# RWKV tail and layer norms by tiles of 128 tokens, ffn token mixes on VectorE, new call order

## The diff under test

The work behind the recurrence (head norm, output projection, second layer norm, ffn) goes by tiles of 128 tokens, and each tile m of a group has its own pair of banks (`of_bank`: bank 3 and 1 for m = 0, bank 2 and 0 for m = 1). The first two layer norms take their statistics and inverse roots by tile as well. The ffn mixes xk and xr are computed on VectorE (`shift2`, `mixk`, `mixr`), the products use the unsplit weights, and GpSimd's `ffnfold` is gone. All five call lists are in a new order. Of the lists, the diff below shows the parts of TensorE's and VectorE's with the tail, and GpSimd's; the other tail functions are cut into tiles in the same way as those shown.

```diff
+        def of_tile(ap, m):
+
+            return two(ap)[:, :, m * P:(m + 1) * P]
+
+        def seqs_of_tile(ap, c, m):
+            return ap[:, c * NB + 2 * m:c * NB + 2 * m + 2, :]
+
+        def of_bank(t, k, m):
+
+            return t["bank"][k - m][:, 0:E]
...
+            def varg(i, m):
+                if m == 1:
+                    pe.wait_ge(S["s"], HS * (i + 1))
+                pe.wait_ge(S["sqg"], 2 * i + m + 1)
+                pe.wait_ge(S["att"], 2 * i + 2)
+                mm(of_bank(T[i], 1, m), C["mean8"], tile(T[i]["sq2"], m)).then_inc(S["varg_mm"], 1)
...
-            def fkmm(i):
-
-                pe.wait_ge(S["xn2"], 2 * (i + 1))
-                pe.wait_ge(S["row2"], i + 1)
-                pe.wait_ge(S["fkg"], 1)
-                xn = T[i]["xn2"][:, :]
-                for m in range(2):
+            def fkmm(i, m):
+
+                pe.wait_ge(S["xk"], 4 * i + 2 * m + 2)
+                for f in range(2):
                     for c in range(2):
-                        mm(two(T[i]["bank"][2][:, :])[:, m, :], Wc("fk", c, m * P), now_half(xn, c), c == 0, False)
-                    for c in range(2):
-                        last = mm(two(T[i]["bank"][2][:, :])[:, m, :], fkf[:, c * E + m * P:c * E + (m + 1) * P],
-                                  before_half(xn, c), False, c == 1)
+                        last = mm(of_bank(T[i], 3, m)[:, f * P:(f + 1) * P], Wc("fk", c, f * P),
+                                  tile(T[i]["xk"], m)[:, c * P:(c + 1) * P], c == 0, c == 1)
                 last.then_inc(S["fk_mm"], 1)
 
-            def frmm(i):
-
-                pe.wait_ge(S["xn2"], 2 * (i + 1))
-                pe.wait_ge(S["row2"], i + 1)
-                pe.wait_ge(S["frg"], 1)
-                xn = T[i]["xn2"][:, :]
-                for m in range(2):
-                    for c in range(2):
-                        for h in range(2):
-                            mm(tile(T[i]["bank"][0][64 * h:64 * h + 64, :], m), now_half(xn, c)[:, 2 * m + h, :],
-                               W["fr"].rearrange("p (c n) -> p c n", c=2)[:, c, :], c == 0, False)
-                    for c in range(2):
-                        for h in range(2):
-                            last = mm(tile(T[i]["bank"][0][64 * h:64 * h + 64, :], m), before_half(xn, c)[:, 2 * m + h, :],
-                                      frf[:, c * E:(c + 1) * E], False, c == 1)
+            def frmm(i, m):
+
+                pe.wait_ge(S["xr"], 4 * i + 2 * m + 2)
+                for c in range(2):
+                    last = mm(of_bank(T[i], 1, m), tile(T[i]["xr"], m)[:, c * P:(c + 1) * P],
+                              W["fr"].rearrange("p (c n) -> p c n", c=2)[:, c, :], c == 0, c == 1)
...
+            def spread(i, m, k, after, src, done, both_done):
+
+                dve.wait_ge(S[after], 2 * i + m + 1)
+                v.bn_stats(stats(T[i], k, m), tile(src, m)).then_inc(S[done], 1)
+                dve.wait_ge(S[done], 2 * i + m + 1)
+                v.bn_aggr(moments(T[i], k)[:, 2 * m:2 * m + 2], stats(T[i], k, m)).then_inc(S[both_done], 1)
...
             def normal(i, k, m, src, rstd_done, dst, done):
-                dve.wait_ge(S[rstd_done], 2 * (i + 1))
+                dve.wait_ge(S[rstd_done], 4 * i + 2 * m + 2)
...
+            def gate(i, m):
+                dve.wait_ge(S["rstdg"], 4 * i + 2 * m + 2)
+                dve.wait_ge(S["xhg"], 2 * i + m + 1)
+                y = tile(T[i]["xhg"], m)
+                v.tensor_tensor(y, y, tile(T[i]["rstd2"], m), ALU.mult).then_inc(S["yg0"], 1)
+                dve.wait_ge(S["yg0"], 2 * i + m + 1)
+                v.tensor_tensor(two(y), two(y), of_tile(T[i]["ggb"], m), ALU.add).then_inc(S["yg"], 1)
...
             def res2(i, m):
                 dve.wait_ge(S["wo1_mm"], 2 * i + m + 1)
-                v.tensor_tensor(tile(T[i]["x2"], m), T[i]["bank"][2 + m][:, 0:E], tile(T[i]["x0"][:, :], m), ALU.add)\
+                v.tensor_tensor(tile(T[i]["x2"], m), of_bank(T[i], 3, m), tile(T[i]["x0"][:, :], m), ALU.add)\
                     .then_inc(S["x2"], 1)
 
+            def shift2(i, m):
+                dve.wait_ge(S["xn2"], 4 * i + 2 * m + 2)
+                dve.wait_ge(S["row2"], i + 1)
+                xn = T[i]["xn2"][:, :].rearrange("p (c b t) -> p c b t", c=2, b=NB)[:, :, 2 * m:2 * m + 2, :]
+                v.tensor_tensor(tile(T[i]["sx2"], m).rearrange("p (c b t) -> p c b t", c=2, b=2), xn[:, :, :, 0:L],
+                                xn[:, :, :, 1:L + 1], ALU.subtract).then_inc(S["sx2"], 1)
+
+            def ffn_mix(i, m, vec, dst, done):
+                dve.wait_ge(S["sx2"], 2 * i + m + 1)
+                for c in range(2):
+                    part = slice(c * P, (c + 1) * P)
+                    v.scalar_tensor_tensor(seqs(tile(dst, m)[:, part]), seqs(tile(T[i]["sx2"], m)[:, part]), V(vec, c),
+                                           seqs_of_tile(now(T[i]["xn2"][:, :]), c, m), ALU.mult, ALU.add)\
+                        .then_inc(S[done], 1)
+
+            def mixk(i, m):
+                ffn_mix(i, m, "fmk", T[i]["xk"], "xk")
+
+            def mixr(i, m):
+                ffn_mix(i, m, "fmr", T[i]["xr"], "xr")
...
+            def rsqrt_of(i, m, n, k, after, done):
+
+                rstd = rstds(T[i], n)[:, m:m + 1]
+                rsqrt(2 * i + m, after, 2 * i + m + 1, moments(T[i], n)[:, 2 * m + 1:2 * m + 2], k, rstd, rstd, done)
...
+            def xn2f(i, m):
+                act.wait_ge(S["tr2_mm"], 2 * i + m + 1)
+                for c in range(2):
+                    s.activation(seqs_of_tile(now(T[i]["xn2"][:, :]), c, m), seqs(of_bank(T[i], 1, m)[:, c * P:(c + 1) * P]),
+                                 ACT.Identity, bias=V("ln2b", c), scale=V("ln2w", c)).then_inc(S["xn2"], 1)
...
+            def kkf(i, m):
+                n = 2 * i + m
+                krelu = tile(T[i]["krelu"], m)
+                act.wait_ge(S["fk_mm"], n + 1)
+                s.activation(krelu, of_bank(T[i], 3, m), ACT.Relu).then_inc(S["krelu"], 1)
+                act.wait_ge(S["krelu"], n + 1)
+                s.activation(krelu, krelu, ACT.Square).then_inc(S["kk"], 1)
+
+            def rexp(i, m):
+                act.wait_ge(S["fr_mm"], 2 * i + m + 1)
+                s.activation(tile(T[i]["rr"], m), of_bank(T[i], 1, m), ACT.Exp, scale=-1.0).then_inc(S["re"], 1)
...
-            def ffnfold(k):
-                pool.wait_ge(S["w1b_in"], 16)
-                fold(W["fk"], "fk", fkf, "fmk", "fkf", "fkg")
-                fold(W["fr"], "fr", frf, "fmr", "frf", "frg")
...
-            acc(0, 0); gmm(1); vrep(1, 2); centerb(0); acc(0, 1); centerg(0); vrep(1, 3); varg(0); wo1(0, 0)
-            rukmm(1); wo1(0, 1); acc(1, 0); acc(1, 1); centerb(1); centerg(1); tr2(0, 0); tr2(0, 1); varg(1)
-            fkmm(0); wo1(1, 0); wo1(1, 1); frmm(0); tr2(1, 0); tr2(1, 1); fvmm(0); fkmm(1); frmm(1); fvmm(1)
...
+            vrep(0, 3); dec1(1); rukmm(0); k1mm(1); r1mm(1); dec2(1); vrep(1, 0); gmm(1); vrep(1, 1); acc(0, 0)
+            acc(0, 1); centerb(0, 0); centerb(0, 1); centerg(0, 0); varg(0, 0); vrep(1, 2); centerg(0, 1)
+            vrep(1, 3); rukmm(1); varg(0, 1); wo1(0, 0); centerb(1, 0); centerb(1, 1); acc(1, 0); acc(1, 1)
+            wo1(0, 1); tr2(0, 0); centerg(1, 0); centerg(1, 1); varg(1, 0); varg(1, 1); tr2(0, 1); fkmm(0, 0)
+            wo1(1, 0); wo1(1, 1); frmm(0, 0); fvmm(0, 0); tr2(1, 0); frmm(0, 1); tr2(1, 1); fkmm(0, 1)
+            fkmm(1, 0); frmm(1, 0); frmm(1, 1); fkmm(1, 1); fvmm(0, 1); fvmm(1, 0); fvmm(1, 1)
...
-            outer(1, 1); receive(0, 3); gatep(1); scan(1, 0); outer(1, 2); scan(1, 1); xhgf(0); outer(1, 3)
-            ggate(1); gate(0); scan(1, 2); scan(1, 3); bonusf(1); receive(1, 3); res2(0, 0); res2(0, 1)
-            spread2(0); normal2(0, 0); normal2(0, 1); xhgf(1); gate(1); res2(1, 0); res2(1, 1); spread2(1)
-            normal2(1, 0); normal2(1, 1); rgatep(0); rkf(0, 0); rkf(0, 1); outf(0, 0); outf(0, 1); rgatep(1)
...
+            scan(1, 0); scan(1, 1); outer(1, 2); gatep(1); scan(1, 2); xhgf(0, 0); ggate(1); outer(1, 3)
+            xhgf(0, 1); gate(0, 0); scan(1, 3); bonusf(1); receive(1, 3); res2(0, 0); gate(0, 1); spread2(0, 0)
+            normal2(0, 0); res2(0, 1); spread2(0, 1); shift2(0, 0); xhgf(1, 0); xhgf(1, 1); mixk(0, 0)
+            normal2(0, 1); mixr(0, 0); gate(1, 0); gate(1, 1); shift2(0, 1); res2(1, 0); spread2(1, 0)
+            res2(1, 1); spread2(1, 1); normal2(1, 0); mixr(0, 1); mixk(0, 1); rgatep(0, 0); normal2(1, 1)
+            shift2(1, 0); mixk(1, 0); mixr(1, 0); rkf(0, 0); shift2(1, 1); mixr(1, 1); rgatep(0, 1); mixk(1, 1)
+            rgatep(1, 0); rgatep(1, 1); outf(0, 0); rkf(0, 1); outf(0, 1); rkf(1, 0); outf(1, 0); rkf(1, 1)
+            outf(1, 1)
...
-            kbdg(0, 1); kbdg(0, 2); row1f(0); row2f(0); kbdg(0, 3); kbdg(1, 1); xbf(0); row1f(1); kbdg(1, 2)
-            xbf(1); ffnfold(0); w1fold(0); kbdg(1, 3); add_x(0, 1); s8uf(0); add_x(0, 2); add_x(0, 3); e0f(0)
```

(114 more changed lines are left out.)

100 lines of the change are left out of this document (29 added, 71 removed).

## What the kernel has to compute

```python
x = layernorm0(gqa(x, ctx, mask) @ Wo + bo + x) * gamma + beta      # 8 heads of keys, 4 groups, head size 8
xn = ln(x, ln1_w, ln1_b)
sx = token_shift(xn, row1)                 # the token before, minus the token; a given row at t = 0
x5 = xn + sx * (maa_stack + (tanh((xn + sx * maa_x) @ maa_w1)) @ maa_w2)    # five mixes
r, k, v, g, w = projections of x5          # w = exp(-exp(decay)), g = silu(...)
for t in range(64):                        # per head of size 8, state s is 8 x 8
    out[t] = r[t] @ (u * k[t] v[t] + s);  s = k[t] v[t] + w[t] * s
att = normalize(out, by head of 8) * gn_w + gn_b
x = x + (att * g) @ Wo.T
xn2 = ln(x, ln2_w, ln2_b)
sx2 = token_shift(xn2, row0)
xk = xn2 + sx2 * ffn_maa_k;  xr = xn2 + sx2 * ffn_maa_r
return x + sigmoid(xr @ ffn_Wr.T) * (relu(xk @ ffn_Wk.T) ** 2 @ ffn_Wv.T)
```

## Where the time went without the edit

| | before |
|---|---|
| time, median of 3 runs | 139.2 us (138.78 to 139.43) |
| the profiled execution: its time, its span | 138.78 us, 136.9 us |
| spans of the 8 cores | 135.6 to 136.9 us |
| PE busy | 119.7 us (87%), 924 instructions |
| DVE busy | 92.9 us (68%), 172 instructions |
| ACT busy | 70.3 us (51%), 161 instructions |
| POOL busy | 52.9 us (39%), 57 instructions |

### Its profile

One profiled execution on the slowest core, in us unless ns is written; L12 is line 12 of the kernel. 1 busy time (PEld: TensorE's weight loads), 2 busy tenths in 40 slices (PEclk: granted clock), 3 DMA queues, 4 the chain that ended last, 5 costly groups with the idle time before them and its releaser, 6 DMA issues.

```text
span 136.9 us, 2453 instructions; the slowest of 8 cores (135.6 to 136.9 us)
## 1 busy us (share of the span) xinstructions
PE 119.7 (87%) x924; PEld 73.4 (54%) x924; DVE 92.9 (68%) x172; ACT 70.3 (51%) x161; POOL 52.9 (39%) x57
## 2 busy tenths in 40 slices
PE   0499999999999998998998999997539899999970
PEld 0455655356483766785545685451135258678640
DVE  0052997785988925895369999999999844515023
ACT  0305268686766879354581597642850262264350
POOL 7007487398000000971905998944726000000000
PEclk9999999999999999999999999999995999999999
DMA  3999998100000000000000000000000000000202
GB/s 79 239 266 248 246 298 353 43 5 0 2 7 0 0 5 0 0 0 0 5 0 2 0 0 0 5 0 0 0 2 0 0 0 0 5 0 0 77 0 77
DMA packets 3483, 6.73 MB, mean 49 GB/s; under 512 B 1040, under 2 KB 1936, under 8 KB 3216
## 3 DMA queue, kind: packets, MB, share of 16 engines
q1 hardware_dynamic: 2880, 6.00, 14.8%
q10 hardware_dynamic: 592, 0.58, 1.7%
HBM read 6.05 MB, written 0.52 MB: 48 GB/s over the span
## 4 chain that ended last, share of the span: by engine, by line
PE 54%; DVE 25%; issue 9%; ACT 6%; DMA 3%; DVEq 0%
PE bank L267 48%; DVE wide L743 9%; PE bank L340 5%; DMA w_sb<-w 3%; DVE wide L734 2%; DVE stat L641 2%; DVE mid L711 2%; DVE wide L748 2%; DVE mid L659 1%; ACT mid L903 1%; ACT mid L901 1%; PE bank L375 1%; DVE small L723 1%; DVE small L728 1%; ACT mid L912 1%
## 5 line engine op out<-in xcount | busy, mean ns | idle before, releaser
L267 PE MATMUL bank<-mid,w_sb 128*128 128x256 f32 (+2 forms) x128 | 22.9, 379 | 0.8 <-ACT mid L912 0.4
L267 PEld LDWEIGHTS bank<-mid,w_sb 128*128 128x128 f32 (+2 forms) x128 | 16.9, 181 | 7.8 <-issue 3.2
L1119 POOL TENSOR_TENSOR mid<-mid,xn 128x512 f32<-128x512 f32 x8 | 9.5, 1188 | 26.2 <-DVE mid L711 25.8
L743 DVE TENSOR_TENSOR_SCAN wide<-bank,wide 128x512 f32<-128x512 f32 x16 | 18.5, 1205 | 0.0
L1108 POOL TENSOR_TENSOR wide<-small,wide 128x1024 f32<-128x1024 f32 x6 | 14.1, 2355 | 8.3 <-DVE wide L743 8.2
L267 PE MATMUL bank<-wide 128*64 128x512 f32 x64 | 16.0, 604 | 0.0
L617 DVE TENSOR_REDUCE mx<-bank 128x8 f32<-128x512 f32 x16 | 11.0, 685 | 4.1 <-PE bank L267 4.1
L267 PE MATMUL bank<-w_sb,mid 128*128 128x256 f32 x32 | 8.8, 417 | 3.6 <-DVE mid L762 3.6
L839 ACT COPY wide<-bank 128x512 f32<-128x512 f32 x16 | 9.3, 586 | 5.1 <-PE bank L340 5.0
L833 ACT ACTIVATE wide<-wide 128x512 f32<-128x512 f32 x16 | 9.7, 630 | 4.3 <-DVE wide L621 4.1
L621 DVE TENSOR_TENSOR wide<-bank,mx 128x512 f32<-128x512 f32 x16 | 11.1, 692 | 1.1
(11 more groups left out here) (108 smaller groups left out, 200.9 us busy)
## 6 DMA issues: line engine op xcount, KB each, us to landing
w_sb<-w SPq DMA_DIRECT2D x1, 1536.0 KB, 15.1
w_sb<-w SPq DMA_DIRECT2D x1, 1120.0 KB, 13.2
small<-cT SPq DMA_DIRECT2D x2, 256.0 KB, 6.0
small<-xT SPq DMA_DIRECT2D x2, 256.0 KB, 7.2
xb<-xtok SPq DMA_DIRECT2D x2, 256.0 KB, 10.9
out<-mid SPq DMA_DIRECT2D x4, 128.0 KB, 1.8
rowv_sb<-rowv SPq DMA_DIRECT2D x1, 384.0 KB, 10.5
cst<-consts SPq DMA_DIRECT2D x1, 344.0 KB, 10.3
```

The lines of the kernel that those rows point to most:

```text
L267: return nc.tensor.matmul(out, lhsT, rhs, start=start, stop=stop, skip_group_check=True)
L743: v.tensor_tensor_scan(column(T[i]["a"], j), T[i]["bank"][0][:, :], column(T[i]["a"], j), 0.0, ALU.mult, ALU.add).then_inc(S["s"], 1)
L1119: g.tensor_tensor(seqs(T[i]["mix"][n]), seqs(T[i]["mix"][n]), now(T[i]["xn1"][:, :]), ALU.add)\
```

## Expected

TensorE was taken to bound the stretch behind the recurrence; VectorE's new end there gave a net 4.7 us, with 0.7 us ahead of the tail 5.4 us in all, so 133.8 us, range 131.0 to 137.3.

## Timing with the edit

New time over old: 0.9521, so faster.

The changed kernel takes 132.31 us (132.19 to 133.63, four runs) where the kernel before takes 139.22 us beside it. The ratio is 0.9521, with a 95% interval of 0.9462 to 0.9580. The prediction was 133.8 us, with a range of 131.0 to 137.3.

What follows compares the result with a forecast made beforehand.

Steps and rivals of the forecast that it cites:

- halving the ffn products on TensorE: Ffn behind the last scan: products with the folded halves go, shedding about 7 to 8 us of TensorE work.
- TensorE bounds the kernel behind the recurrence: From 111.35 us on, waits are almost only TensorE, busy 22.35 of 22.60 us from 110.0 to 132.6 us.
- 7 to 8 us shed: TensorE's saving in the ffn, from dropped products that took 4.1 us (fkf) and 4.1 us (frf).
- Four differences and sixteen mixes: VectorE's new ffn work: 1.7 us for differences of 128x256 plus 4.8 us for mixes of 128x128, 6.5 us.
- The step that missed: After the last scan: VectorE's summed work plus idling sets its end, near 129.5 us instead of 134.2.
- 20 us of work plus 3.5 us of idling: VectorE after the last scan: 13.5 us old work with 6.5 us new, plus 3.5 us allowed for waiting.
- The net gain in the tail: Behind the last scan: VectorE ends near 129.5 us instead of 134.2, a net 4.7 us.
- overlap in one clause: Behind the last scan: tiles of 128 let the halves overlap, though VectorE would not stay full; no separate size.
- 0.7 us ahead of the tail: Before the tail: less GpSimd folding and the new order gain tenths, more small instructions cost some; 0.7 us gained.
- total of 5.4 us: Whole kernel: net 4.7 us in the tail and 0.7 us ahead of it.
- The other side: Ffn: later scans and TensorE gaps bring back the half clock, giving 141 us; chance of slower by over 0.5%: 0.05.

## Review

### Why the prediction came true, and where a step of it missed

"Tail" is here the stretch from the start of VectorE's last recurrence scan to the start of the last output addition: 29.5 us before, 23.5 us after.

**The main cause.** The forecast was that halving the ffn products on TensorE would be worth more than the mixes on VectorE cost. In the kernel before, the ffn products ran with split weights, on the normalized tokens and on the same tokens one step earlier. Unsplit weights on inputs mixed by VectorE halve them. That is the main cause of the 6.9 us: with this part alone undone (tiles, bank pairs and new order kept) the kernel took 138.92 us, the same as before (ratio 1.0005, interval 0.9981 to 1.0029). With this part alone done, in the old order and on whole groups, it took 135.18 us against 138.86. It thus brings 3.7 us by itself and 6.6 us with tiles and new order around it.

**What bounds the tail.** The forecast said that TensorE bounds the kernel behind the recurrence. This held: from the start of the last scan TensorE is busy 27.00 of 29.90 us before. Two variants with tiles, the new order and no mixes differ only in split or unsplit ffn weights, with GpSimd's early folding of the split ones. With 20.2 us of TensorE work from the last scan on the tail was 22.6 us, with 28.1 us it was 30.1 us, and the times were 131.56 and 138.92 us. The forecast of 7 to 8 us shed was somewhat high: on whole groups in the old order TensorE had 6.7 us less work (20.30 against 27.00), and in the changed kernel 6.2 us less (20.82). The forecast added up the busy times of the two groups of matmuls that go, 4.1 + 4.1 us. Such times overlap with those of other groups: from 103 us on, core 0 of before, TensorE's groups add up to 30.9 us, while TensorE is busy 27.2 us.

**The price on VectorE.** Four differences and sixteen mixes were put at 6.5 us from a 128x256 addition and an estimated 0.30 us for a mix of 128x128. Their records show 1.7 us for the differences and 4.7 us for the mixes, 6.4 us in all; a mix lasts 345 ns but overlaps the next a little. Leaving all of them out took only 5.2 us off VectorE's busy time, as they overlap their neighbours too. The other part of the 7.6 us by which VectorE's work in the tail grew, 2.3 us, is there without any mix: it comes from passes cut in two and from one more gate step that the new list has behind the last scan. In the trace of the whole-group variant a mix of 128x256 takes 481 ns, so half the width costs 72% of the time. The Trainium skill's page "VectorE: DVE Perf Modes", in the section on the errata of Trainium2, says that small tiles each pay a fixed latency which a large one pays once. By that the 345 ns beside 481 ns is what one would expect, and the trace agrees.

**The step that missed.** The forecast let the sum of VectorE's work set the new end: 20 us of work plus 3.5 us of idling after the last scan. The sum itself was close: from the end of the last scan at 104.7 us to 127.4 us on core 0, VectorE worked 19.8 us and idled 2.9 us. But it is not what sets the end. With all differences and mixes left out, and tiles and order kept, VectorE had 5.2 us less work in the tail and the tail fell from 23.5 to 22.6 us only; the kernel took 131.56 us. So the mixes give back about 0.9 us with tiles, where the forecast had the end move with every microsecond of them. On whole groups in the old order they give back 1.4 us (135.18 us with the mixes, 133.78 us without). The net gain in the tail was forecast as 4.7 us and measured as 6.0. Of the 1.3 us between them 0.4 is a misreading: 134.2 us, taken as the end of VectorE's work before, is where its last addition starts on that core. The rest is 0.6 us less idling than the 3.5 allowed, 0.2 us less work and 0.2 us of rounding. In the traces the gain reads more simply: from the last scan on TensorE stands idle about 3 us both before (29.9 - 27.0) and after (23.9 - 20.8), so the tail shrank by what TensorE shed.

**Tiles and order.** The forecast credited the tiles with overlap in one clause and gave less folding and the new order 0.7 us ahead of the tail. There 0.1 us was gained: the last scan starts at 103.55 us instead of 103.65. From 68.4 us to the start of the last scan VectorE has the same work, 34.01 of 34.80 us before and 34.04 of 35.10 us after, and an earlier first scan only moves it around. This miss and that in the tail went opposite ways (0.6 us too much, 1.3 us too little). That the total of 5.4 us came somewhat nearer to the measured 6.9 by it was luck. The last 0.8 us of the 6.9 is not in the medians of the cores and stays open; in later executions before took 138.86 us and not 139.22. In the tail, tiles and order are worth nothing while TensorE is full: with split weights the tail was 30.1 us against 29.5 before, and the time the same. Once TensorE has gaps they are worth 2.9 us (135.18 us without them, 132.3 with). The tiles alone do not bring these: with tiles, unsplit weights and mixes, but every list in the old order, the tail was 25.4 us, 0.7 us less than on whole groups, and the kernel took 137.28 us. It needs the order to put steps of the other tile or the other group between the two tiles of a step. Some 2 us of the 137.28 are in the slowest core, told in the last section.

**The other side.** The feared way to a slower kernel was the half clock coming back in the ffn. It did not: from 107.5 to 125 us every core of before and after had the full clock, and the half clock lay between 98 and 107 us before and between 96 and 107 us after. On core 7 of the profiled execution the tail was 24.0 us instead of 23.5, though not by the half clock: up to the last long block of matmuls its chain keeps core 0's distances from the last scan within 0.1 us (121.17 - 105.2 us, 119.42 - 103.5 us). Then its granted clock fell to 0.81, between the two levels, and the last twelve matmul records took 3.23 us instead of 2.76:

```profile
core 7: us, PE busy (x) PEld busy (x) DVE busy (x) ACT busy (x) POOL busy (x), PEclk, DMA share, GB/s
127.00:128.00 1.00, 1.00 (x6) 0.84 (x5) 0.79 (x3) 0.94 (x3) 0.00 (x0) 0.81 0.09 31
```

The records, start and length in us, core 7:

```profile
125.42 3.23 PE L276 MATMUL bank<-w_sb,mid 128*128 128x256 f32 x12
```

The same records on core 0, at a granted clock of 1.00:

```profile
123.66 2.76 PE L276 MATMUL bank<-w_sb,mid 128*128 128x256 f32 x12
```

### What to carry to other kernels

Before cutting steps into tiles for overlap, look whether the bounding engine has gaps to fill: with TensorE full, the same tiles and order that were worth 2.9 us brought nothing. Take work off the bounding engine first, even if a neighbour pays as much for it: here 6.2 us less on TensorE for 7.6 us more on VectorE was a gain of 6.0 us in the tail. A neighbour that is 88% busy afterwards need not be the new bound; leave its new work out once and see how much of it comes back.

### What the runs showed of the hardware

TensorE's granted clock falls to half on every core traced here somewhere between 96 and 106 us, and where it falls decides what it costs. Take the kernel with tiles, unsplit weights and mixes but every list in the old order. Its core 4 has a stretch of 25.4 us from the start of the last scan to the start of the last output addition:

```profile
core 4: us, PE busy (x) PEld busy (x) DVE busy (x) ACT busy (x) POOL busy (x), PEclk, DMA share, GB/s
95.00:97.50 2.50, 1.85 (x8) 0.68 (x4) 2.50 (x5) 2.29 (x6) 1.74 (x3) 1.00 0.01 3
97.50:100.00 2.50, 0.00 (x0) 0.00 (x0) 2.47 (x6) 1.41 (x4) 1.80 (x1) 0.97 0.00 0
100.00:102.50 2.50, 2.41 (x6) 1.96 (x7) 2.47 (x5) 1.06 (x3) 0.00 (x0) 0.50 0.01 3
102.50:105.00 2.50, 2.00 (x8) 1.34 (x6) 2.50 (x3) 0.00 (x0) 1.84 (x1) 0.85 0.00 0
105.00:107.50 2.50, 1.40 (x12) 0.34 (x16) 2.50 (x5) 0.00 (x0) 0.50 (x1) 1.00 0.00 0
```

Core 1 of the same execution, where that stretch is 27.8 us:

```profile
97.50:100.00 2.50, 0.00 (x0) 0.00 (x0) 2.47 (x5) 1.41 (x5) 2.04 (x1) 1.00 0.00 0
100.00:102.50 2.50, 2.16 (x10) 1.93 (x11) 2.46 (x5) 1.31 (x4) 0.00 (x0) 1.00 0.01 3
102.50:105.00 2.50, 0.69 (x4) 0.27 (x2) 2.50 (x3) 0.00 (x0) 1.60 (x1) 1.00 0.00 0
105.00:107.50 2.50, 1.31 (x8) 0.32 (x12) 2.50 (x4) 0.00 (x0) 0.74 (x1) 0.55 0.00 0
107.50:110.00 2.50, 2.50 (x13) 0.49 (x10) 1.44 (x6) 0.10 (x1) 0.00 (x0) 0.50 0.00 0
110.00:112.50 2.50, 2.50 (x7) 2.00 (x8) 0.82 (x2) 1.34 (x7) 0.00 (x0) 0.58 0.00 0
```

Both cores run the same program. On core 4 the granted clock (0.50, which is 1.2 of 2.4 GHz) fell at the end of 97.5 to 100 us, a stretch without a matmul, and was back at full before the last scan had ended at 105.3 us, under VectorE's cover. On core 1 it stayed full through that gap and fell only after TensorE had been busy 0.69 of 2.5 us from 102.5 to 105. It then held through the sums, centers and variances that stand in the chain behind the scan. On core 4 the chain waits for VectorE until 107.2 us and then has 3.00 us of matmuls, on core 1 it is in matmuls from 106.2 us on for 6.71 us:

```profile
107.17 3.00 PE bank L276 x16
```

and

```profile
106.19 6.71 PE bank L276 x24
```

These matmuls end at 110.2 us on core 4 and at 112.9 us on core 1, although core 1's last scan started only 0.3 us later, and the stretch behind the scan grew by 2.4 us. A time is that of the slowest of eight cores, so one such core is enough. The Trainium skill's page "TensorE: Matmul & The Clock Gate", Part 1, says that the half rate is the default state and that activity releases it. The order of events on both cores agrees, but for core 1's first gap, which the full clock outlasted: the clock fell behind a stretch of 0.00 us (core 4) and 0.69 us (core 1) of matmuls in 2.5, and rose again while TensorE was busy 2.00 to 2.50 us in 2.5.
